# The first 1x1 convolution of the second pair of images, in one pass over all channels and spread through HBM

## What was changed

For the second pair the first 1x1 convolution becomes 8 matmuls after unit 34, over all 128 partitions (both images, 64 channels each), with one block-diagonal matrix of weights for 2 x 16 outputs. A group of 32 output rows holds one of four horizontal positions. One activation copies the bank to SBUF; after unit 36 four transfers write it to HBM, after unit 44 four read it back onto the partitions on which the units need it, and after unit 52 two activations apply scale, bias and ReLU. At the start two activations fill the matrix of weights and eight copy scale and bias to the partitions of the spread layout. The first pair is left as it was.

```diff
-RED_AT = {29: 0, 31: 1}
+RED_AT, RED_WRITE_AT, RED_READ_AT, RED_RELU_AT = 34, 36, 44, 52
...
+        wboth = sb("wboth", [128, HALVES, 2, OH])
+        half_scale = sb("half_scale", [128, HALVES])
+        half_bias = sb("half_bias", [128, HALVES])
...
+        RD = nc.dram_tensor("reduced_dram", (128 // 4, 4, PY * JN), F32, kind="Internal").ap()
...
-                    "red": (r_done, 8 * p + 4 * (k + 1)),
+                    "red": (r_read, 1) if p > 0 else (r_done, 4 * (k + 1)),
...
+        reduced = xn[:, 4 * JN:(4 + PY) * JN]
+        spread = xn[:, 0:4 * JN].rearrange("m (h b n) -> m h b n", h=HALVES, b=2)
...
+                pool.memset(wboth[:].rearrange("p a b c -> p (a b c)").bitcast(U32), 0).then_inc(zeroed, 1)
...
+            def reducing_weights():
+
+                act.wait_ge(span_loaded, SPAN_LOADS)
+                for b in range(2):
+                    act.activation(wboth[C * b:C * (b + 1), :, b],
+                                   t_par[C * b:C * (b + 1), P_VT:P_VT + O].rearrange("p (h o) -> p h o", h=HALVES),
+                                   ACT.Copy).then_inc(wboth_ready, 1)
...
+            def spread_scales():
+
+                act.wait_ge(taps_ready, 1)
+                for t in range(2):
+                    for h in range(HALVES):
+                        to, src = slice(64 * t, 64 * t + 64), slice(64 * h, 64 * h + 64)
+                        act.activation(half_scale[to, h:h + 1], red_scale[src], ACT.Copy).then_inc(half_ready, 1)
+                        act.activation(half_bias[to, h:h + 1], red_bias[src], ACT.Copy).then_inc(half_ready, 1)
+
+            def copy_reduced():
+
+                act.wait_ge(r_ready, 3)
+                act.activation(reduced.rearrange("m (y n) -> m y n", y=PY), bank("red", 1, 0)[:, :, 0:JN],
+                               ACT.Copy).then_inc(r_read, 1)
+
+            def write_reduced():
+
+                act.wait_ge(r_read, 1)
+                for px in range(PX):
+                    act.dma_start(RD[OH * px:OH * (px + 1)].rearrange("o k n -> k o n"),
+                                  reduced[32 * px:32 * px + 32]).then_inc(r_written, 16)
+
+            def read_reduced():
+
+                act.wait_ge(r_written, 16 * PX)
+                for t in range(2):
+                    for dy in range(PY):
+                        to = 64 * t + 32 * dy
+                        act.dma_start(xn[to:to + 32, 0:4 * JN].rearrange("m (k n) -> m k n", k=4),
+                                      RD[:, :, JN * dy:JN * (dy + 1)]).then_inc(r_spread, 16)
+
+            def relu_spread():
+
+                act.wait_ge(half_ready, 4 * HALVES)
+                act.wait_ge(r_spread, 16 * 2 * PY)
+                for h in range(HALVES):
+                    act.activation(R[:, 1, h, :].rearrange("m (n b) -> m b n", b=2), spread[:, h],
+                                   ACT.Relu, bias=half_bias[:, h:h + 1], scale=half_scale[:, h:h + 1]).then_inc(r_done, 1)
...
             pairs_of_weights()
+            reducing_weights()
...
+            spread_scales()
             for p in range(PAIRS):
...
-                    if more and n in RED_AT:
-                        relu(p + 1, RED_AT[n])
+                    if more and n == RED_AT:
+                        copy_reduced()
...
+                    if more and n == RED_WRITE_AT:
+                        write_reduced()
+                    if more and n == RED_READ_AT:
+                        read_reduced()
+                    if more and n == RED_RELU_AT:
+                        relu_spread()
...
+            def reduce_both():
+
+                turn("red", 1, 0)
+                pe.wait_ge(wboth_ready, 2)
+                for dy in range(PY):
+                    cy, yp = (dy + PAD) // 2, (dy + PAD) % 2
+                    for px in range(PX):
+                        rhs = xn4[:, cy:cy + JY, PAD + px:PAD + px + W - PX + 1:PX, yp]
+                        mm = pe.matmul(bank("red", 1, 0)[32 * px:32 * px + 32, dy, 0:JN],
+                                       wboth[:].rearrange("p h b o -> p (h b o)"),
+                                       rhs.rearrange("p y x -> p x y"), start=True, stop=True)
                 mm.then_inc(r_ready, 1)
...
-                    if more and n in RED_AT:
-                        reduce(p + 1, RED_AT[n])
+                    if more and n == RED_AT:
+                        reduce_both()
...
-                    dve.wait_ge(r_done, 8 * (p + 1))
+                    dve.wait_ge(r_done, 8 + 2 * p)
```

More of the change, by code:

```diff
@@ L95 @@
 SPAN_LOADS, CONV_LOADS, LOADS, PAIRED_LOADS = 16 * 2, 16, 16 * 4, 16 * 4
-ZEROS = 13
+ZEROS = 14
 PATCHES = 16 * JX * len(ROW_SETS)
@@ L140, in turns @@
                 order.append(("t", p + 1, T_AT[n]))
-            if p + 1 < PAIRS and n in RED_AT:
-                order.append(("red", p + 1, RED_AT[n]))
+            if p + 1 < PAIRS and n == RED_AT:
+                order.append(("red", p + 1, 0))
             if UNITS * p + n in OUTPUTS_AT:
@@ L253, in build @@
         r_done = sem("r_done")
+        r_read = sem("r_read")
+        r_written = sem("r_written")
+        r_spread = sem("r_spread")
+        wboth_ready = sem("wboth_ready")
+        half_ready = sem("half_ready")
         patches_in = [sem(f"patches_in{i}") for i in range(LOAD_SEMS)]
@@ L857, in reduce @@
                                                rhs.rearrange("p y x -> p x y"), start=(px == 0), stop=(px == PX - 1))
+                mm.then_inc(r_ready, 1)
+            def reduce_both():
[8 more added lines that the diff above has]
+                                       rhs.rearrange("p y x -> p x y"), start=True, stop=True)
                 mm.then_inc(r_ready, 1)
```

## The program it belongs to

```
x = x + L0_conv(gn(x))                       # binary 3x3 convolution, 64 channels
v = gn(x)
r = einsum('oc,bchw->bohw', w_r, v) + b_reduce      # 64 channels -> 16: the first 1x1 convolution
r = relu((r - bn_mean) * scale + bn_beta)
ker = einsum('oc,bchw->bohw', w_s, r) + b_span      # 16 -> 49 taps * 16 groups
for ki in range(7):
    for kj in range(7):
        out = out + pad(v)[:, :, :, ki:ki+H, kj:kj+W] * ker[:, :, ki*7 + kj][:, :, None]
x = x + out
```

## The kernel as it stood

| | |
|---|---|
| time, median of 3 runs | 232.86 us (232.66 to 233.07) |
| the profiled execution's own time | 234.45 us |
| its span, the slowest core | 232.7 us (cores: 226.4 to 232.7) |
| TensorE busy | 212.3 us, 91% |
| VectorE busy | 183.1 us, 79% |
| GpSimd busy | 140.1 us, 60% |
| ScalarE busy | 62.2 us, 27% |
| moved by DMA | 48.88 MB, mean 210 GB/s |
| share of GpSimd's fold (L587) in the chain that ended last | 41% |

### One profiled run, no edit

How to read it: one execution, slowest core, us unless ns; L and a number is a source line. 1 busy time by engine, 2 the same in 40 slices (tenths; PEclk the granted TensorE clock), 3 DMA queues, 4 the chain that set the end, 5 groups by cost and what they waited for, 6 DMA issues and landing times.

```text
span 232.7 us, 5324 instructions; the slowest of 8 cores (226.4 to 232.7 us)
## 1 busy us (share of the span) xinstructions
PE 212.3 (91%) x2219; PEld 107.5 (46%) x2219; DVE 183.1 (79%) x230; ACT 62.2 (27%) x72; POOL 140.1 (60%) x160
## 2 busy tenths in 40 slices
PE   7769999995499699999979999999999999999992
PEld 3324457651243245556525444444444445454551
DVE  2585889943199999994559989899898999989944
ACT  4061667254000572124240101001011510061231
POOL 5055024000077697777257999999999994689600
PEclk9967999999799999999999999999999999999996
DMA  5991083929996597395699999979697633073133
GB/s 134 278 304 36 19 190 72 239 55 284 334 301 278 151 322 285 118 339 238 229 210 269 357 305 391 287 247 344 144 315 242 208 79 82 1 318 79 42 158 120
DMA packets 14520, 48.88 MB, mean 210 GB/s; under 512 B 1726, under 2 KB 7279, under 8 KB 14319
## 3 DMA queue, kind: packets, MB, share of 16 engines
q1 hardware_dynamic: 8400, 40.48, 53.8%
q10 hardware_dynamic: 6096, 8.06, 13.2%
HBM read 34.87 MB, written 12.48 MB: 204 GB/s over the span
## 4 chain that ended last, share of the span: by engine, by line
POOL 41%; PE 20%; DMA 11%; issue 11%; DVE 10%; ACT 4%; SPq 1%; ACTq 1%; POOLq 0%; DVEq 0%
POOL folded L587 41%; PE ybank L776 6%; PE ybank L875 6%; DVE prod L1184 5%; DMA patches<-parts_dram 4%; DMA xs<-x_dram 3%; DMA parts_dram<-parts 3%; PE obank L906 3%; ACT parts L650 2%; PE ybank L955 2%; PE obank L890 1%; ACT xn L633 1%; DVE xs L1198 1%; ACT wspan L672 1%; ACTq L656 1%
## 5 line engine op out<-in xcount | busy, mean ns | idle before, releaser
L587 POOL TENSOR_TENSOR folded<-prod 128x448 f32<-128x448 f32 x111 | 126.5, 1150 | 57.2 <-DVE prod L1184 54.5
L1184 DVE TENSOR_TENSOR prod<-ybank,relu 128x896 f32<-128x896 f32 x112 | 122.4, 1103 | 22.9 <-PE ybank L875 13.3
L875 PE MATMUL ybank<-patches,wspan 120*64 120x448 f16 x896 | 95.1, 360 | 9.8 <-DMA patches<-parts_dram 5.4
L875 PEld LDWEIGHTS ybank<-patches,wspan 120*64 120x64 f16 x896 | 47.0, 111 | 59.9 <-DVE prod L1184 23.2
L681 ACT ACTIVATE osb<-obank,alpha 128x448 f32<-128x448 f32 x13 | 8.2, 633 | 83.1 <-PE obank L906 55.2
L906 PE MATMUL obank<-folded,esum 128*32 128x448 f32 x222 | 24.1, 545 | 0.0
L890 PE MATMUL obank<-patches,wbias 120*32 120x448 f16 x448 | 23.8, 354 | 0.0
L776 PE MATMUL ybank<-signs,convw 128*128 128x448 bf16 x63 | 15.0, 407 | 2.2 <-ACT signs L621 2.2
L890 PEld LDWEIGHTS obank<-patches,wbias 120*32 120x32 f16 x448 | 10.7, 96 | 11.5 <-issue 4.3
L666 ACT ACTIVATE relu<-ybank,red_bias,red_scale 64x392 f32<-64x392 f32 x16 | 11.7, 729 | 15.7 <-PE ybank L856 15.4
L856 PE MATMUL ybank<-xn,wred 64*32 64x196 f32 x256 | 14.7, 589 | 0.0
(11 more groups left out here) (117 smaller groups left out, 133.4 us busy)
## 6 DMA issues: line engine op xcount, KB each, us to landing
patches<-parts_dram SPq DMA_DIRECT2D x28, 960.0 KB, 10.3
xs<-x_dram SPq DMA_DIRECT2D x8, 392.0 KB, 8.1
parts_dram<-parts SPq DMA_DIRECT2D x3, 1024.0 KB, 8.3
sums_dram<-osb ACTq DMA_DIRECT2D x13, 224.0 KB, 6.2
signs<-sums_dram ACTq DMA_DIRECT2D x13, 224.0 KB, 5.6
out_dram<-xs SPq DMA_DIRECT2D x2, 896.0 KB, 3.6
parts_dram<-parts ACTq DMA_DIRECT2D x3, 512.0 KB, 5.6
blocks<-signs SPq DMA_DIRECT2D x4, 290.0 KB, 4.7
```

The source lines that it names most:

```text
L587: pool.tensor_tensor(folded[:, u % FOLDED, :], prod[:, u % 2, 0, :], prod[:, u % 2, 1, :], ALU.add).then_inc(fold_done, 1)
L875: mm = pe.matmul(bank("unit", p, n)[64 * t:64 * t + 64, h, 0:N], wspan[0:ROWS, stack, 2 * gp + t, h, :], of_group(e, stack, 2 * gp + t), s ...
L1184: dve.tensor_tensor(prod[:, u % 2].rearrange("m h (n c) -> m h n c", c=GC), bank("unit", p, n)[:, :, 0:N].rearrange("m h (n c) -> m h n c" ...
```

## Expected

The prediction took GpSimd's fold to set the pace where the change acts: 232.9 us, minus 6.7 of reduction stalls, plus 0.3 of added work, made 226.5 us, range 223.5 to 230.5, with the HBM trip hidden.

## Timing with the edit

The edit cost 6.4% of the run time.

The changed kernel takes 248.5 us (248.04 to 250.55), the kernel before 233.0 us beside it: a ratio of 1.064, 95% interval 1.061 to 1.067. It is slower by 15.5 us. In the run of 250.55 us the cores of one die ran slower, at a lower granted clock, so the ratio leaves it out. The profiled execution took 248.44 us, with a span of 246.6 us on its slowest core (core 0; before it was core 5 with 232.7).

The account below looks back on a forecast made before the run.

Parts of the forecast that it names:

- The fold sets the pace: Where the change acts, the kernel goes at the pace of GpSimd's fold, 1.205 us each, fed by VectorE's products and TensorE's taps.
- the reductions cost about 9 us of stalls, of which 2.3 stay: From 101.30 to 123.30 us, the two reductions stall the folds about 9.0 us; the change cuts this to 2.3, gaining 6.7.
- the two groups of transposes: Transposes taken to lie from 101.30 to 123.30 us, 1.09 us of TensorE each, not counted as cost of the reductions.
- The 0.3 us for the work added at the start: One copy, ten tiny activations and a memset at the start were charged 0.3 us.
- The new matmuls take 1.8 us: The second pair's reduction as 8 matmuls of 392 columns: 1.8 us of TensorE, plus 0.5 for copy or disturbed rhythm.
- 128 of 196 columns: The old reductions were counted as 128 matmuls of 196 columns, taking 7.4 us, eight side by side.
- the prediction's own rate: From the old reduction matmuls with the same strided reads: 2.4 ns per column and tile.
- The transfers just fit: The HBM trip has 24 us from unit 36 to 56; two transfers of 10.3 us, like patch loads, just fit.
- These are smaller: The trip's transfers, 0.4 MB out and 0.8 MB back, are smaller than the patch loads whose 10.3 us was used.
- The patches have a reserve of ten microseconds: Patch loads come in about ten microseconds early, so they should not take over as the limit.
- The strongest way to the other side: Write and read queue behind patches, 20 us each; second pair's first product waits 16 us: 242 us; chance of slower 0.08.

## Afterwards

### Why the prediction was wrong

**The main cause.** The reduced values make a round trip through HBM while the DMA engines are full with patch loads, and the first product of the second pair waits 19.8 us for them. The kernel took 248.5 us in place of 233.0. The four transfers out took 20.3 us and the four back 22.4, 42.7 in place of the 24 us that there are between unit 36 and unit 56. With the same eight transfers put on SyncE's queue ahead of the second pair's patches the kernel took 230.84 us in place of 248.5; with the patches of the second pair held back instead, the read landed in 4.2 us (median) in place of 16.4; without the transfers the kernel took 228.7 us.

**The fold sets the pace, and the reductions cost about 9 us of stalls, of which 2.3 stay.** Right in its mechanism: between the folds of unit 35 and unit 55 the chain of waits is nearly all fold in both kernels. Between the folds of unit 27 and unit 55 the kernel gained 5.7 us where the prediction had 6.7, since the reduction still stops the folds for 3.4 us in place of 2.3; without the trip the whole kernel gained 4.6 us. Only one of the two groups of transposes that the prediction's sum took off lies in the stretch of 101.30 to 123.30 us, at 108.33; the other begins at 98.77, but the pause of the fold that follows it, 1.13 us at 102.43, falls into the stretch, so the sum holds. The 0.3 us for the work added at the start cannot be told apart: fold 27 came 1.4 us earlier, on another core.

**The new matmuls take 1.8 us.** Mis-sized by two. The changed kernel's rows of this line, instructions of the program by source:

```profile
L936 PEld LDWEIGHTS ybank<-xn,wboth x16: 107/118/141, 109.0 to 110.7; 128*32 128x32 f32 x16
L936 PE MATMUL ybank<-xn,wboth x16: 845/942/1049, 109.0 to 111.6; 128*32 128x392 f32 x16
```

The source has 8 matmuls (2 x 4), the trace 16, and 3.61 us of TensorE. Each of these float32 matmuls is recorded twice. The "128 of 196 columns" of the prediction were records, and the 8 were matmuls of the source: each of the two old portions is 32 matmuls of the source, not 64 as the description of the kernel before has it, and 64 records. By the prediction's own rate, 2.4 ns per column and tile, 16 records of 392 columns on four tiles make 3.8 us; measured were 2.3 ns. So the rate was right and the count was not. The reduction went from 7.4 to 3.6 us of TensorE, and the gap that it leaves in the chain is 3.38 us.

**The transfers just fit: two of 10.3 us in 24 us.** This step failed and decided the result. The 10.3 us were the median of all 28 patch loads over the whole kernel. In the kernel before the DMA engines were already 0.95 and 1.01 busy from 118 to 132 and from 132 to 140 us, and the transfers that it issued from 115 to 140 us took longer (KB each, median us from issue to landing):

```profile
patches<-parts_dram SPq DMA_DIRECT2D x7, 960.0 KB, 13.1
signs<-sums_dram ACTq DMA_DIRECT2D x2, 224.0 KB, 13.2
sums_dram<-osb ACTq DMA_DIRECT2D x2, 224.0 KB, 12.4
```

Two of 13.1 us are 26 us, already more than the 24 there are. With the trip among them the patch loads of that stretch took 16.2 us in the changed kernel. "These are smaller" was taken for an advantage. It was none: a transfer of 196 KB took 16.4 us, and from 144 to 148 us its queue moved 155 packets of 1.4 KB on average while that of the patches moved 155 of 6.9 KB. With the read in packets of half the size it was 167 of 0.7 KB beside 167 of 6.8 KB. And the sum took the queue for empty, while ScalarE's own sums go in it and ScalarE waits for the write in line. With all the transfers made and nobody waiting for the read, VectorE still waited 9.3 us and the kernel took 238.8 us.

**The patches have a reserve of ten microseconds.** Right as the changed kernel goes: TensorE waits for no patches from 100 to 200 us. That says little of the second pair's, as TensorE stood for 18.3 us itself while they came in. And the reserve is small: with the trip ahead of them in SyncE's queue the last patches of the first pair were asked for 8 us later, and TensorE waited 3.7 us for them.

**The strongest way to the other side, at 242 us.** It named what happened: both transfers at about 20 us, a wait of 16 us. Measured were a write of 20.3 us, a read of 22.4, a wait of 19.8 us and 248.5 us. That both came near 20 us is luck in part: the 20.3 us of the row that it took them from are the time over which SyncE issued six loads in three pairs, waiting for TensorE between them, and these loads landed in 7.3 to 14.5 us each. Of the 6.5 us between, 3.8 are the wait, about 1 is the smaller gain, and 1.2 lie behind unit 56, where TensorE starts again at a granted clock of 0.50 (1.2 GHz), to which it had fallen while it stood, and the folds have to wait once for 1.33 us at 169.65; the rest is not accounted for. This way had 8 chances in 100, on a sum that filled 20.6 of 24 us by a median over the whole kernel.

### What to carry to other kernels

Before work is moved off a busy engine by way of HBM, read how long transfers of that queue take in that very stretch, not their median over the kernel, and count every one that must land before the next can be issued: here the stretch of the kernel before gave 26 us for two where the whole kernel's median gave 20.6, and the trip in place took 42.7. Here small packets beside large ones got their turn by number and not by bytes (155 of 1.4 KB beside 155 of 6.9 KB in 4 us), and an engine that issues in order hands their delay on to all that it does. It can pay to put such a trip into the queue ahead of the bulk loads that are not urgent: here the same bytes took the kernel from 6.4% slower to 1.4% faster.

### What was not expected of the hardware

- Two queues with work shared the DMA engines packet for packet at either size: 155 to 155 at 1.4 and 6.9 KB in the changed kernel, 167 to 167 at 0.7 and 6.8 KB with the read in packets of half the size (bytes divided by packets, 144 to 148 us). In the 4 us in which the read was issued it was 157 to 47, and the reason for that stays open.
- With no patch loads in SyncE's queue a read of 196 KB on ScalarE's queue landed in 3.3 to 5.9 us; beside the patch loads in 12.6 to 20.2.
- A float32 matmul of the source is two instructions in the trace: 8 are 16 records and 3.61 us at 392 columns, in four groups of 32 output columns. The float32 transposes are one each: 32 of the source, in the kernel before from 87 to 110 us, are 32 records.
- A column cost 2.3 ns per tile in the matmuls of the reduction, with their strided reads (3.61 us for 16 records of 392 columns on four tiles), and 0.95 ns in the sums of folded tiles (1.71 us for 16 of 448 columns on four tiles). Nothing here shows the reason.
